# Summing four experts' products by two additions of halves, in place of one strided reduction

## What was changed

The reduction over the innermost axis of a rearranged view, which reads 8 x 4 x 32 products and writes 8 x 32 sums, becomes an addition of experts 2 and 3 onto experts 0 and 1, in place (8 x 2 x 32 results), and an addition of the two halves of that into the mixture (8 x 32 results). Both are steps.

```diff
                 dve.wait_ge(gated, u + 1)
-                step(nc.vector.tensor_reduce(out=mixture[:, TILE_FROM[u]:TILE_FROM[u + 1], :],
-                                             in_=prod[:, 0:n].rearrange("p t e o -> p t o e"), axis=AX.X, op=ALU.add))
+                step(nc.vector.tensor_tensor(prod[:, 0:n, 0:E // 2], prod[:, 0:n, 0:E // 2], prod[:, 0:n, E // 2:], ALU.add))
+                step(nc.vector.tensor_tensor(mixture[:, TILE_FROM[u]:TILE_FROM[u + 1], :], prod[:, 0:n, 0], prod[:, 0:n, 1], ALU.add))
```

## The program it belongs to

```python
y = relu(batchnorm(depthwise_conv3x3(x, dw_w)))
q = einsum('nchw,dc->ndhw', y, proj_w) + proj_b              # D = 64
dist2 = sum(q*q) + sum(p*p) - 2 * q.p                        # to E = 4 prototypes
weights = softmax(-abs(gamma) * dist2, axis=experts)
expert_out = einsum('nchw,eoc->neohw', y, expert_w)
mixed = einsum('neohw,nehw->nohw', expert_out, weights)      # the sum over 4 experts
out = relu(batchnorm(mixed) + x)
```

## The kernel as it stood

| | before |
|---|---|
| median time | 1364.58 us |
| profiled execution: time, span | 1376.81 us, 1375.0 us |
| spans of the 8 cores | 1342.5 to 1375.0 us |
| PE, DVE, ACT, POOL busy | 1038.6, 1114.3, 709.5, 587.4 us |
| the sum over experts (L782, DVE) | 190.4 us in 99 instructions |
| its first and last start | 686.2 and 1280.0 us |

### Its profile

How to read it: one execution, slowest core, us unless ns; L and a number is a source line. 1 busy time by engine, 2 the same in 40 slices (tenths; PEclk the granted TensorE clock), 3 DMA queues, 4 the chain that set the end, 5 groups by cost and what they waited for, 6 DMA issues and landing times.

```text
span 1375.0 us, 18037 instructions; the slowest of 8 cores (1342.5 to 1375.0 us)
## 1 busy us (share of the span) xinstructions
PE 1038.6 (76%) x6344; PEld 742.3 (54%) x6344; DVE 1114.3 (81%) x1961; ACT 709.5 (52%) x744; POOL 587.4 (43%) x532
## 2 busy tenths in 40 slices
PE   4666666676677666666699999889999899979056
PEld 1222222232233232232399999789999789979033
DVE  7777777777777677777588888988888988898997
ACT  3555655556555555655455555445555355544015
POOL 7778777887778787878200000000000000000477
PEclk9889999989988999898799999999999999999578
DMA  6999999999999999999598888546665455543528
GB/s 182 318 317 317 304 319 315 316 313 316 311 299 301 313 320 315 312 312 304 191 269 257 254 246 254 189 151 206 207 207 190 151 197 183 184 154 122 210 82 338
DMA packets 110360, 345.43 MB, mean 251 GB/s; under 512 B 35712, under 2 KB 55360, under 8 KB 102080
## 3 DMA queue, kind: packets, MB, share of 16 engines
q1 hardware_dynamic: 97616, 338.66, 75.1%
q0 software_dynamic: 8192, 4.81, 1.7%
q10 hardware_dynamic: 4464, 0.83, 0.3%
HBM read 228.56 MB, written 115.61 MB: 250 GB/s over the span
## 4 chain that ended last, share of the span: by engine, by line
DVE 39%; DMA 31%; PE 11%; POOL 7%; ACT 4%; issue 4%; POOLq 2%; SPq 1%; ACTq 0%; DVEq 0%
DMA taps_x_kept_then_mixture<-in_x 30%; DVE taps_x_kept_then_mixture L782 13%; PE psum L447 9%; DVE taps_x_kept_then_mixture L776 9%; DVE q_norm L767 4%; POOL taps_x_kept_then_mixture L527 4%; ACT exps L614 2%; DVE stats L753 2%; POOLq L154 2%; DVE exp_total_inverse L774 1%; DVE distances L769 1%; DVE distance_beyond_nearest L771 1%; DVE gates L775 1%; DVE nearest L770 1%; DVE exp_total L773 1%
## 5 line engine op out<-in xcount | busy, mean ns | idle before, releaser
L447 PE MATMUL psum<-taps_x_kept_then_mixture 128*64 128x392 f32 x2048 | 428.9, 567 | 214.9 <-POOL taps_x_kept_then_mixture L527 121.5
L479 PE MATMUL psum<-xperts_projection_linear,n_conv_then_y_then_x_own 128*128 128x196 f32 x3136 | 552.9, 335 | 45.3 <-ACT n_conv_then_y_then_x_own L600 45.2
L479 PEld LDWEIGHTS psum<-xperts_projection_linear,n_conv_then_y_then_x_own 128*128 128x128 f32 x3136 | 524.5, 192 | 73.5 <-ACT n_conv_then_y_then_x_own L600 67.0
L447 PEld LDWEIGHTS psum<-taps_x_kept_then_mixture 128*64 128x64 f32 x2048 | 182.3, 153 | 421.4 <-issue 331.8
L527 POOL COPY taps_x_kept_then_mixture<-taps_x_kept_then_mixture 16x1344 f32<-16x1344 f32 x128 | 323.9, 2531 | 120.6 <-DMA taps_x_kept_then_mixture<-in_x 119.9
L667 DVE COPY taps_x_kept_then_mixture<-taps_x_kept_then_mixture 32x2688 f32<-32x2688 f32 x128 | 203.3, 1589 | 149.1 <-DMA taps_x_kept_then_mixture<-in_x 148.9
L552 POOL TENSOR_TENSOR ept_and_stats_then_x_own<-ept_and_stats_then_x_own,affine 128x1568 f32<-128x1568 f32 x4 | 38.3, 9598 | 634.3 <-DVE affine L730 621.7
L561 ACT ACTIVATE taps_x_kept_then_mixture<-taps_x_kept_then_mixture 16x1344 f32<-16x1344 f32 x128 | 169.2, 1322 | 210.0 <-DMA taps_x_kept_then_mixture<-in_x 209.7
L705 DVE BATCH_NORM_STATS2 ept_and_stats_then_x_own<-n_conv_then_y_then_x_own 128x6 f32<-128x392 f32 x512 | 252.4, 556 | 13.4 <-ACT n_conv_then_y_then_x_own L581 9.4
L600 ACT ACTIVATE n_conv_then_y_then_x_own<-n_conv_then_y_then_x_own,affine 128x1024 f32<-128x1024 f32 (+1 forms) x198 | 232.1, 1220 | 8.4 <-DMA n_conv_then_y_then_x_own<-conv_scratch 8.2
L581 ACT ACTIVATE n_conv_then_y_then_x_own<-psum 128x1568 f32<-128x1568 f32 x128 | 188.7, 1475 | 51.5 <-PE psum L447 46.0
(11 more groups left out here) (108 smaller groups left out, 429.6 us busy)
## 6 DMA issues: line engine op xcount, KB each, us to landing
taps_x_kept_then_mixture<-in_x SPq DMA_DIRECT2D x128, 784.0 KB, 13.9
conv_scratch<-n_conv_then_y_then_x_own SPq DMA_DIRECT2D x128, 688.0 KB, 13.7
n_conv_then_y_then_x_own<-conv_scratch SPq DMA_DIRECT2D x85, 1024.0 KB, 6.4
out<-taps_x_kept_then_mixture SPq DMA_DIRECT2D x16, 784.0 KB, 4.0
n_conv_then_y_then_x_own<-conv_of_last_columns SPq DMA_DIRECT2D x12, 1024.0 KB, 5.3
conv_of_last_columns<-taps_x_kept_then_mixture SPq DMA_DIRECT2D x11, 768.0 KB, 10.0
ept_and_stats_then_x_own<-in_x_own SPq DMA_DIRECT2D x7, 784.0 KB, 7.2
taps_x_kept_then_mixture<-in_x POOLq DMA_DIRECT2D x256, 18.0 KB, 6.5
```

Source lines behind the costliest of these rows:

```text
L447: done = nc.tensor.matmul(psum[p % 2][h * POS:(h + 1) * POS, j * BANK:j * BANK + SUB], taps_at[:, block % 2, 2 * (p % BLOCK_PAIRS) + h, :] ...
L479: done = nc.tensor.matmul(unit_psum(u)[:, t, 0:COLUMNS], y[:, u % CV_SLOTS, g, t * P:(t + 1) * P], weights[:, g, :], start=g == 0, stop=g ...
```

## On the chip

Faster: a run takes 3.7% less time than it did.

| | before | after |
|---|---|---|
| median time, us | 1366.83 (5 runs) | 1324.84 (5 runs) |
| ratio to before | | 0.9634, 95% interval 0.9605 to 0.9663 |
| span of the profiled execution, us | 1375.0 | 1323.0 |
| first sum to last sum (start of L782), core 4, us | 686.2 to 1280.0: 593.8 | 684.8 to 1228.7: 543.9 |
| the same, range over the 8 cores, us | 591.7 to 595.2 | 543.2 to 546.0 |

The ratio leaves disturbed executions out, which the medians hold. Where the 50 us lie is told by the stretch from the first to the last sum, which differs by under 4 us between cores: it is 49.9 us shorter on core 4, nearly all of the 52.0 us of the span. First stage and tail together are only 2.1 us shorter, and the gain lies in the second stage.

The account below looks back on a forecast made before the run. VectorE's loop was taken to bound the second stage, 0.20 us over TensorE. Ordinary units' 16 us plus statistics units' 10 to 16 made 26 to 32 us off, less 1 or 2 for loads: 1338 us, range 1328 to 1351.

Parts of the forecast that it names:

- VectorE paces the stage, and y is late because VectorE is: Second stage: VectorE's loop sets the 5.77 us unit, 0.20 us over TensorE, which idles that long for ScalarE's late y.
- The pair costs 0.9 to 1.25 us, and the loop is 0.65 to 1.0 us shorter: VectorE, second stage: two additions replace a 1.95 us sum, at 1.2 or 1.6 ns an element, plus a 0.04 us gap.
- The upper cost, 1.6 ns an element: Price taken from an addition reading two SBUF tiles late in the kernel; it puts the two additions at 1.25 us.
- Ordinary units become TensorE-bound at 5.57 us and give 0.20 us each: Second stage, some 82 units without added statistics: TensorE's busy time becomes the limit, 16 us saved in all.
- The units with statistics give VectorE's whole saving, 10 to 16 us: Second stage, about 16 units where statistics are added: VectorE stays the limit, so each gives the whole 0.65 to 1.0 us.
- The rest of VectorE's gain turns to idle time: Second stage: what VectorE saves beyond the 26 to 32 us total becomes waiting; no separate size given.
- 1 to 2 us lost to loads with less slack: Deduction of 1 or 2 us for loads with less slack while the DMA share is high.
- additions run at 2.5 ns an element: Strongest contrary case: pair about 2.1 us, VectorE's loop up 0.13 us in 98 units, 1377 us; slower by over 1%: 0.03.
- TensorE's granted clock falls to 0.9: Weaker contrary case: busier TensorE gets 0.9, not 1.0; unit about 6 us, time unchanged; within 1%: 0.09.

## Review

### Why the forecast of 1338 us was right in direction and short in size

The cause of the measured gain: before, VectorE's serial loop of 5.77 us paced every unit of the second stage; two additions of 0.69 and 0.42 us in place of a strided reduction of 1.95 us took about 0.80 us out of it, and the pace passed to TensorE, which needs only 5.31 us for a unit when nothing holds it. That gives 0.46 us in each of some 82 units and 0.79 us in each of some 16 with statistics, 50 us; the stretch from the first to the last sum fell from 593.8 to 543.9 us, the ratio was 0.9634. The step of the forecast that failed is the size given to TensorE's unit, 5.57 us.

- *VectorE paces the stage, and y is late because VectorE is.* Right. With the kernel of before lightened elsewhere by the same 0.8 us (the sum of the projection's squares and its addition to the distances left out, the strided sum kept) the ratio was 0.9636, the same as for the change. So the gain is VectorE's shorter loop, and nothing that belongs to the additions as such.
- *The pair costs 0.9 to 1.25 us, and the loop is 0.65 to 1.0 us shorter.* Right: 1.11 us and about 0.80. The upper cost, 1.6 ns an element, was read wrongly. It was taken for an addition of two SBUF tiles, but the row is the multiplication of the mixture by the batch norm's scale in the third stage, and its mean of 2517 ns mixes very different durations. The median is 1780 ns, 1.14 ns an element, and the longest, in a stretch where GpSimd is busy too, 5081 ns:

```profile
L799 DVE TENSOR_TENSOR taps_x_kept_then_mixture<-taps_x_kept_then_mixture,affine x16: 1778/1780/5081, 1291.6 to 1361.0; 128x1568 f32<-128x1568 f32 x16
```

  That 1.11 us lies inside the range owes something to luck: in the second stage, where GpSimd is idle, the additions take 1.35 ns an element for 512 and 1.65 for 256. The step from 256 to 512 costs 0.27 us, so some 0.15 us of each is fixed (an estimate from these two), and a price per element taken from 1024 products leaves most of it out.
- *Ordinary units become TensorE-bound at 5.57 us and give 0.20 us each.* This is the step that failed. That they become TensorE-bound is right; the size is not. 5.57 us was the busy time of a unit that begins and ends beside a wait. It holds 0.10 us of a slow start and 0.16 us by which the last record overhangs the spacing of 0.166 us. When units follow each other at once both vanish, and the unit is 32 x 0.166 = 5.31 us. That is 0.26 us in 82 units, 21 us, nearly all of what the forecast lacked. It was to be seen before: 32 records of 0.33 us do not fit into 5.57 us unless they overlap, and four of them at the end of a unit took 0.83 us. The idle time of TensorE, 0.20 us a unit, was only the lower bound of the 0.46 us that the removed wait gave back. The rival explanation, that the strided sum had slowed TensorE, fell: with the strided sum kept and no wait left, the unit was 5.31 us too.
- *The units with statistics give VectorE's whole saving, 10 to 16 us.* Right: 8.01 us became 7.22 in the eight longest, the other eight lost 0.8 us each too, and the 16 gave about 13 us.
- *The rest of VectorE's gain turns to idle time.* Right: 0.37 us idle in each ordinary unit, with a loop of about 4.97 us of its own. With 0.45 us of work put back (the second addition done twice) the unit grew by only 0.13 us and the stage by about 17 us, not by the 44 us that 98 units of 0.45 would give.
- *1 to 2 us lost to loads with less slack.* Not seen: from 700 to 1230 us ScalarE waited for a load once, for 0.2 us.
- *The time ends on the other side if additions run at 2.5 ns an element, or stays the same if TensorE's granted clock falls to 0.9.* Neither came: 1.35 to 1.65 ns, and from 700 to 1220 us the clock was 1.00 in every stretch of 40 us. Both were also priced wrongly. At 2.5 ns the 768 results take 1.92 us, not 2.1, so with one more step of 0.04 us the loop would have stayed as it was and not have grown by 0.13 us. A TensorE unit of 5.57 us would be 6.2 us at 0.9, not 6, and so above the old 5.77: 82 such units would cost some 34 us more, and less the 10 to 16 us of the units with statistics the kernel would have become some 20 us slower, and not stayed the same.

What stays open: how the 0.10 us of slow start divides between the first weight load, which must wait for y, and the first matmul. No run isolated it. Where TensorE waited for its PSUM half and not for y (the strided sum moved behind the next unit's distances), the weight load began 0.03 us ahead of the first matmul and the unit showed 5.54 us instead of 5.57.

### What to carry to other kernels

When a wait in front of a pipelined engine is about to vanish, price its stretch by the spacing of its instructions inside an unbroken run, not by busy time: the busy time of a run that a wait cuts off contains a start and an overhang that the next run would cover. Then draw every closed loop (here VectorE's own 5.77 us, TensorE's 5.31 us, and the loop through both halves of PSUM), since a saving counts only down to the next longest, and a reordering that shortens one may lengthen another: moving the strided sum between a unit's distances and its product freed y and won nothing, as the PSUM half was held longer (5.83 us a unit, ratio 0.999). For this sum over four slabs, contiguous additions of halves (1.11 us) beat the strided reduction on VectorE (1.95 us), and changing the layout for a contiguous reduction (1.22 us) won nothing, as the producer then wrote with the stride (0.8 us more).

### What the runs showed of the hardware that was not expected

- A stride on VectorE costs as much on the writing as on the reading side: 1024 floats read 128 bytes apart took 1.95 us and contiguous 1.22; written 16 bytes apart 2.03 to 2.06 us and contiguous 1.22.
- TensorE can show 40.00 us busy of 40 and still not be at its pace. With a unit every 5.43 us (the second addition done twice) the profile had 238 matmul records in that stretch at a busy time of 40.00, with one every 5.31 us (the changed kernel) 244 at the same busy time:

```profile
980.00:1020.00 40.00, 40.00 (x238) 38.87 (x237) 34.35 (x90) 23.81 (x31) 0.00 (x0) 1.00 0.68 226
```

- Before, on the core of the profile, three units in or just behind statistics blocks took TensorE 7.26 or 7.27 us rather than 5.57, each behind a wait of 2.4 us; three others behind the same wait took 5.57. The mean granted clock over stretches of 40 us with the slow ones was 0.95 to 0.96 for the 1.00 elsewhere. Most of it was hidden, as VectorE was the limit there (8.0 us a unit all the same); one of the three was not, the next sum came 0.6 us late, and that is at most 0.6 us of the 50. Slow units of this kind are on all eight cores of the kernel before (waits of 2.4 us) and on all eight with the second addition done twice (waits of 2.1 us). They are on none of the eight cores of the changed kernel or of the one with the sum of the squares left out, where these waits are 1.6 us. No run changed the wait alone.
